# Row counts of a graph attention kernel: one more VectorE fold, four pieces instead of eight on TensorE

### What does this kernel compute?

```python
def gnn(inst_feature, aggregator_matrix, rel_pair_index, Wq, bq, Wk, bk):
    sub, obj = rel_pair_index[:, 0], rel_pair_index[:, 1]
    q = (inst_feature[sub] @ Wq.T + bq).reshape(-1, HEADS, DK)
    k = (inst_feature[obj] @ Wk.T + bk).reshape(-1, HEADS, DK)
    att = ((q * k).sum(-1) / np.sqrt(DK)).T
    scores = zeros((HEADS, n, n)).at[:, sub, obj].set(att)
    scores = where((1.0 - aggregator_matrix).astype(bool)[None], -inf, scores)
    scores = scores.at[:, di, di].set(1e-07)
    attn = softmax(scores, axis=2)
    return (attn.sum(axis=0) / HEADS) @ inst_feature
out = layernorm(x + gnn(x, adj, ...), axis=-1)   # x: 2048 x 512 f32, adj: 2048 x 2048, 10000 edge pairs
```

### What does the change do?

After the halving, VectorE adds the two halves of the folded tile again, in place and in bf16, so that 512 columns are left; for tiles 0 to 3 one instruction does it for all four. TensorE waits for this fold and sums four pieces of 128 columns instead of eight.

```diff
--- before.py
+++ after.py
@@ -61,7 +61,7 @@
 
         sem = sems("", """x_r0 x_r1 x_r2 x_r3 x_r4 x_r5 a_first0 a_first1 a_first2 a_first3 a_tile0 a_tile1 a_tile2 a_tile3 a_tile4 a_tile5
             edges_in edge_tail edge_pad diag_in weights_in biases_in adj_lot0 adj_lot1 adj_lot2 adj_lot3 adj_lot4
-            x_high x_low masks_made halves products raw_copied raw_marked raw_saved0 raw_saved1 raw_saved2 out_done
+            x_high x_low masks_made halves quarters products raw_copied raw_marked raw_saved0 raw_saved1 raw_saved2 out_done
             edge_index edge_split edge_values edge_distinct const_vector const_pool const_eye base_exp
             diag_flag diag_gain live scan totals prefix prefix_copied live_count ranks
             counts counts_copied counts_kept base_den base_weight base_shift base_ready
@@ -545,6 +545,15 @@
                 dve.wait_ge(sem.counts, max(FIRST, t - 1))
                 src = mask_of(t).bitcast(f32)
                 v.tensor_tensor(cs[:, t % 2, :], src[:, 0:N // 2], src[:, N // 2:N], ALU.add).then_inc(sem.halves, 1)
+                dve.wait_ge(sem.halves, t + 1)
+                fold = cs[:, t % 2, :]
+                v.tensor_tensor(fold[:, 0:N // 4], fold[:, 0:N // 4], fold[:, N // 4:N // 2], ALU.add).then_inc(sem.quarters, 1)
+
+            def first_quarters():
+
+                dve.wait_ge(sem.halves, FIRST)
+                v.tensor_tensor(cs_first[:, :, 0:N // 4], cs_first[:, :, 0:N // 4], cs_first[:, :, N // 4:N // 2],
+                                ALU.add).then_inc(sem.quarters, FIRST)
 
             def base_rows(n):
 
@@ -718,6 +727,7 @@
             dve.wait_ge(sem.edge_distinct, 1)
             dve.wait_ge(sem.const_vector, 5)
             dve.wait_ge(sem.const_eye, 5)
+            first_quarters()
             mask(4)
             mask(5)
             lot_scan(0)
@@ -1001,11 +1011,11 @@
                 n = set_of(t)
                 if n >= 2:
                     pe.wait_ge(sem.counts_kept, n - 1)
-                pe.wait_ge(sem.halves, max(FIRST, t + 1))
+                pe.wait_ge(sem.quarters, max(FIRST, t + 1))
                 fold = cs_first[:, t, :] if t < FIRST else cs[:, t % 2, :]
-                for j in range(PIECES):
+                for j in range(PIECES // 2):
                     last = mm(count_bank(n)[:, t:t + 1], fold[:, j * P:(j + 1) * P], ones_b[:, 0:1],
-                              start=(j == 0), stop=(j == PIECES - 1))
+                              start=(j == 0), stop=(j == PIECES // 2 - 1))
                 last.then_inc(sem.counts, 1)
 
             def prefix(n):
```

### What did one profiled run look like?

How to read it: one execution, slowest core, us unless ns; L and a number is a source line. 1 busy time by engine, 2 the same in 40 slices (tenths; PEclk the granted TensorE clock), 3 DMA queues, 4 the chain that set the end, 5 groups by cost and what they waited for, 6 DMA issues and landing times.

```text
span 180.6 us, 2341 instructions
## 1 busy us (share of the span) xinstructions
PE 151.7 (84%) x808; PEld 112.8 (62%) x808; DVE 113.6 (63%) x267; ACT 56.3 (31%) x104; POOL 99.1 (55%) x95
## 2 busy tenths in 40 slices
PE   6899899966999999999799999999999999634000
PEld 2468688845677878777578777787777844321000
DVE  2475699679839978869924682987473750376400
ACT  4143242148603254154032324033431077023000
POOL 6777887777777778778877777760000402000200
PEclk9999999995799999999789999999999999996555
DMA  5899999999999986675111111103311243000010
GB/s 146 242 319 344 342 355 386 400 398 401 414 391 382 405 306 182 263 213 195 59 59 63 58 61 59 59 7 113 116 58 62 72 161 116 4 0 5 0 58 0
DMA packets 18610, 32.84 MB, mean 182 GB/s; under 512 B 3874, under 2 KB 9634, under 8 KB 17060
## 3 DMA queue, kind: packets, MB, share of 16 engines
q1 hardware_dynamic: 13300, 27.35, 43.0%
q10 hardware_dynamic: 2448, 4.22, 6.3%
q0 software_dynamic: 2848, 1.10, 3.0%
HBM read 23.99 MB, written 8.67 MB: 181 GB/s over the span
## 4 chain that ended last, share of the span: by engine, by line
PE 54%; DVE 22%; DMA 7%; issue 6%; ACT 4%; SPq 1%; POOL 1%; ACTq 0%; DVEq 0%; POOLq 0%
PE main L986 23%; PE main L987 22%; DMA xs<-x 7%; DVE folds L547 3%; DVE m L540 3%; DVE xs L572 2%; PE e L1050 2%; DVE stats L576 2%; PE e L1059 2%; ACT xs L398 2%; PE e L1064 2%; DVE folds L613 2%; PE e L1007 1%; PE e L1078 1%; ACT stage L385 1%
## 5 line engine op out<-in xcount | busy, mean ns | idle before, releaser
L986 PE MATMUL main<-xh,m 128*128 128x512 f32 x256 | 105.4, 412 | 4.7 <-DVE xs L572 3.1
L317 POOL DMA_INDIRECT adjv<-adj,idx x79 | 93.5, 1184 | 24.7 <-issue 23.8
L987 PE MATMUL main<-xl,m 128*128 128x512 f32 x256 | 102.4, 400 | 0.0
L986 PEld LDWEIGHTS main<-xh,m 128*128 128x128 f32 x256 | 49.6, 194 | 16.5 <-issue 6.1
L987 PEld LDWEIGHTS main<-xl,m 128*128 128x128 f32 x256 | 49.6, 194 | 9.8
L572 DVE SCALAR_TENSOR_TENSOR xs<-main,wrow,xs 128x512 f32<-128x512 f32 x16 | 12.0, 749 | 20.0 <-ACT stage L385 20.0
L406 ACT ACTIVATE xs<-xs,sh,rs 128x512 f32<-128x512 f32 x16 | 13.1, 816 | 27.9 <-DVE sh L584 27.9
L540 DVE TENSOR_SCALAR m<-a 128x2048 fp32r<-128x2048 f32 x12 | 14.5, 1210 | 1.8 <-DMA a<-adj_blocks 1.8
L525 DVE TENSOR_TENSOR xl<-xs,xh 128x512 fp32r<-128x512 f32 (+1 forms) x11 | 10.2, 930 | 8.3 <-ACT xh L379 8.1
L379 ACT ACTIVATE xh<-xs 128x512 fp32r<-128x512 f32 (+1 forms) x11 | 9.1, 828 | 18.0 <-DMA xs<-x 18.0
L547 DVE TENSOR_TENSOR folds<-m 128x1024 bf16<-128x1024 f32 x12 | 14.6, 1215 | 0.0
(11 more groups left out here) (137 smaller groups left out, 94.9 us busy)
## 6 DMA issues: line engine op xcount, KB each, us to landing
a<-adj_blocks SPq DMA_DIRECT2D x12, 1024.0 KB, 9.4
prod_rows<-stage ACTq DMA_DIRECT2D x16, 257.0 KB, 3.3
out<-xs SPq DMA_DIRECT2D x16, 256.0 KB
xs<-x SPq DMA_DIRECT2D x5, 512.0 KB, 9.2
a<-adj_blocks SPq DMA_DIRECT2D x5, 512.0 KB, 10.3
xs<-x SPq DMA_DIRECT2D x6, 256.0 KB, 5.9
a<-adj_blocks SPq DMA_DIRECT2D x6, 256.0 KB, 6.2
adjv<-adj,idx POOLq DMA_INDIRECT x79, 5.8
```

Of the source, the lines that this page charges most:

```text
L317: g.indirect_dma_start(adjv[:, c:c + 1], None, flat, bass.IndirectOffsetOnAxis(idx[:, c:c + 1].bitcast(u32), 0)).then_inc(adj_lot[lot], 16)
L986: mm(main[:, t % 4, :], mask, xh[:, k, :], start=(k == 0), stop=False)
L987: last = mm(main[:, t % 4, :], mask, xl[:, k, :], start=False, stop=(k == T - 1))
```

### What were the times without the change?

| | |
|---|---|
| time, median of 3 runs | 181.05 us (181.04 to 183.97) |
| profiled execution: its own time, its span | 182.57 us, 180.6 us |
| busy, share of the span: TensorE matmul, VectorE, GpSimd, ScalarE | 84%, 63%, 55%, 31% |
| count matmuls (L1007) | 128, 163 ns median of one |
| halving (L547, tiles 4 to 15; L532, tiles 0 to 3) | 12 of 1215 ns; 4 of 1225 ns |
| TensorE busy from 88 to 100 us, and granted clock | 12.0 of 12 us, 0.86 of full speed |
| TensorE and VectorE busy from 80 to 88 us | 6.53 and 7.74 of 8 us |

### What did the forecast say?

VectorE with ScalarE was taken to pace the kernel until about 87 us, TensorE to 143 us, then a serial tail; 181.05 + 2.25 + 0.1 + 0.5 - 0.5 = 183.4 us, 8 times in 10 between 182.0 and 185.1.

### Faster or slower?

The kernel now needs 1.2% more time.

The changed kernel took 183.24 us (median of 20 runs, 181.98 to 184.52), the kernel before 181.57 us in 20 runs (179.30 to 183.97). The ratio is 1.0121, 95% interval 1.0092 to 1.0151: slower, by less than 2%. The medians over all runs differ by 1.67 us (0.9%).

What follows compares the result with a forecast made beforehand.

Steps and rivals of the forecast that it cites:

- main term: VectorE, 53 to 87 us: five folds (tiles 6 to 10), 5 x 0.45 = 2.25 us, all becoming TensorE idle time.
- The saving behind 87 us: Where TensorE bounds the kernel: fewer count matmuls for tiles 10 to 15 save about 0.5 us.
- The start of the long run of products: Before the first output sum: sixteen fewer matmuls (tiles 0 to 3) save some 0.4 us; the fold of tile 4 takes it back.
- Which wait grows: TensorE's idling of 0.47 and 0.99 us for VectorE's one-hot rows: no slack, so the folds' 2.25 us becomes idle time.
- The step that failed: TensorE matmuls after the one-hot gaps: a longer gap may stretch the lower clock, some 0.5 us.
- The clock term: The same some 0.5 us for TensorE's lower clock after the one-hot gaps.
- The strongest rival: Set up for the experiments: lower clock in query matmuls after 147 us (834 instead of 601 ns), ratio 1.01; no chance given.

### Why the change made the kernel slower, and where the prediction was right and wrong

The main cause: five of the new folds, those of tiles 6 to 10, lie on a loop of VectorE and ScalarE that sets the pace up to some 87 us, and they make it 2.3 us longer. There VectorE has nothing to spare: from 53 to 87 us it waited only for ScalarE's copy of the product, 3.5 us in the kernel before and 3.4 in the changed one, and ScalarE waited for VectorE's statistics and weights for 23.5 and 24.2 us. From the counts of tile 5 to the second group of one-hot matmuls the kernel before took 35.25 and 35.47 us in two traces, the changed kernel 37.57 and 37.68. With the fold made for these five tiles alone, that stretch took 37.68 us and the kernel was as slow as with the whole change (ratio 1.0125 against 1.0121, medians 0.8% and 0.9% apart); with the fold made everywhere but there, the stretch took 35.35 us and the kernel was not slower (1.000, interval 0.995 to 1.005).

- *Direction, place and size of the main term* were right. The forecast was that VectorE pays before 87 us, where TensorE's saving is worth nothing, and 2.25 us for five folds of 0.42 us and a wait of 0.03; measured were a fold of 0.425 us and 2.1 to 2.4 us for the stretch. The 0.42 was picked between two rows, 0.42 and 0.69 us, of which neither has the fold's form, and no reason was given for the lower; that it came out was in part luck. Counts in four matmuls without any fold took the stretch to 35.13 us, 0.1 to 0.3 us less, so that most of the saving there is lost.
- *The saving behind 87 us* was forecast at 0.5 us for tiles 10 to 15. In the stretch that TensorE paces, from the second group of one-hot matmuls to the first step behind the products, the changed kernel took 53.19 us in both traces. With eight matmuls for each of these tiles it took 53.71 us in the second trace of the kernel before and 53.78 with the fold kept and eight matmuls: 0.5 to 0.6 us. The first trace of the kernel before (55.28 us) ran at the lower clock early in this stretch and is left out of this reading.
- *The start of the long run of products* was forecast to move by some 0.1 us, a shorter first count against a fold ahead of the first output sum. The first product after the gap started at 42.17 and 42.41 us, before the change at 42.09 and 42.31. The two terms were not as forecast: from the subtraction of the diagonal to the first output sum VectorE took 3.0 us, where it took 2.1, so the fold cost 0.9 and not 0.45 there (0.32 us of it is the gap shown in the last section). The first count was 0.4 us shorter, as forecast (0.55 against 0.95). That the start hardly moved even so is luck: VectorE came to that subtraction 0.8 us sooner in the traces of the changed kernel, and the shorter count explains at most half of that. Over all eight traces the first product started at 42.7 us on average with the fold of tile 4 and at 42.2 without (41.8 to 43.5 in all), and by the counts of tile 5 the two averages were the same, 51.7. The fold of the first four tiles (1.22 us) did go into the wait for tile 5, which fell from 1.8 us to 0.9 and 0.15.
- *Which wait grows* was told only in part. The gaps at the one-hot rows (0.47 and 0.99 us) did not take up the 2.3 us. Most of it is a new wait, 2.1 to 2.2 us ahead of the prefix sum of the second lot of edges at 78 us, the first place after the counts of tile 5 where TensorE has to wait for VectorE.
- *The step that failed* is the half microsecond for a lower clock that a longer gap of TensorE would stretch. The granted clock from 88 to 92 us was 0.57 in one trace of the kernel before and 1.00 in the other, behind the same two gaps, and 1.00 in both traces of the changed kernel. A low stretch at 78 to 82 us in one of these (0.64) cost nothing, for TensorE was ahead of VectorE there: 37.57 us with it, 37.68 without. Nor was the clock lower on average: over whole executions it was 0.931 in 20 of the changed kernel (0.918 to 0.942) and 0.930 in 23 of the kernel before that ran beside the experiments (0.914 to 0.944). Without this term the sum is 2.25 + 0.1 - 0.5 = 1.85 us, between the 1.67 us of the medians and the 2.2 us of the ratio.
- *The number* came nearer than its terms. The forecast rise was 2.35 us on a base of 181.05 us, a median of 3 runs; measured were a rise of 1.67 us in the medians and a base of 181.57 us in 20 runs. The clock term too many and the base too low cancelled, and that 183.4 met 183.24 so closely is luck.

The strongest rival was the tail. In the first pair of traces the query matmuls of the changed kernel took 834 ns each instead of 601, 1.7 us in all, more than the spans differ. In a second pair it was the other way round, 602 ns with the change and 746 without, and the kernel with the fold at tiles 6 to 10 alone had the longer stretch (37.68 us) with 602 ns.

### What carries over to other kernels?

Moving work from the busiest engine to a less busy one pays only in the stretches that the busiest engine paces: here TensorE at 84% and VectorE at 63% of the span said the opposite of what the stretch from 53 to 87 us showed, where VectorE, together with ScalarE, set the pace and TensorE ended up waiting for it. Look for the instruction at which the first engine waits for the second, and price the new work on the loop ahead of it. The same fold, made only for the tiles outside that stretch, cost nothing that could be measured and won nothing either (1.000).

### What was not expected of the hardware?

The lower clock comes and goes between executions of one kernel. Busy time by engine from 88 to 92 us, the kernel before in its first and its second trace (the last three columns are the granted clock, the DMA share and GB/s):

```profile
88.00:92.00 4.00, 4.00 (x12) 3.02 (x10) 3.35 (x6) 0.82 (x2) 3.38 (x3) 0.57 0.02 0
```

```profile
88.00:92.00 4.00, 4.00 (x26) 3.15 (x25) 2.96 (x6) 1.23 (x3) 3.36 (x3) 1.00 0.04 4
```

Ahead of both lie the same gaps of 0.47 and 0.99 us; in the first TensorE ran 12 matmuls in the 4 us, at the lower of its two levels (1.2 GHz) for most of them, in the second 26 at the upper (2.4 GHz), eight of these the short ones of a count. The stretch from the second of these gaps to the first step behind the products was 55.28 and 53.71 us long, so one such fall costs about 1.6 us where TensorE sets the pace, as much as the change itself; with four pieces and no fold, against the changed kernel, it was 54.74 against 53.19, again with one such fall (0.57) and without. The Trainium skill, "TensorE: Matmul & The Clock Gate", section "What's actually happening", says that the activity window by which the gate sets the clock runs freely and does not start anew with a kernel; the two traces agree with that, and do not prove it.

The fold of tile 4 brought a gap that no wait explains. The timeline of VectorE, kernel after:

```profile
39.20 0.16 DVE L574 TENSOR_SCALAR drow<-drow 128x4 f32<-128x4 f32 x1
39.68 1.23 DVE L547 TENSOR_TENSOR folds<-m 128x1024 bf16<-128x1024 f32 x1 [0.32 <-issue]
40.94 0.43 DVE L550 TENSOR_TENSOR folds<-folds 128x512 bf16<-128x512 bf16 x1
```

The same 0.32 us stands there in all four traces of kernels that fold the first four tiles and tile 4, and in none of the other four; why is open, no run was made for it.
